# A residual, linear attention with its feed-forward, and the next feed, put into one stage over groups of four tiles; chunk attention's value matmuls wait for half a tile's probabilities

### Which function is being tuned?

```python
# depth 0: delta-rule chunk attention, then a six-layer local block; depth 1: this
def _L1_attn_ref(x, ln1_w, ln1_b, q_w, q_b, k_w, k_b, v_w, v_b, o_w, o_b, ln2_w, ln2_b, f1_w, f1_b, f2_w, f2_b):
    x_norm = _layer_norm(x, ln1_w, ln1_b)
    Q = jax.nn.elu(_linear(x_norm, q_w, q_b)) + 1.0          # F = 64 features
    K = jax.nn.elu(_linear(x_norm, k_w, k_b)) + 1.0
    V = _linear(x_norm, v_w, v_b)                            # D = 128
    attn = _causal_linear_attn(Q, K, V)
    x = x + _linear(attn, o_w, o_b)
    h = _layer_norm(x, ln2_w, ln2_b)
    h = jax.nn.gelu(_linear(h, f1_w, f1_b), approximate=False)   # 128 -> 512
    return x + _linear(h, f2_w, f2_b)

# _causal_linear_attn, one position:  KV += k v^T;  Ks += k;  out = (q KV) / (q . Ks + 1e-6)
...
h = _layernorm(x) * (1 + ca) + sa                 # depth 0
x = x + ga * _L0_attn_ref(h, ...)                 # chunks of 64: softmax(q k^T) v + 0.1 q M
h = _layernorm(x) * (1 + cb) + sb
x = x + gb * _L0_ffn_ref(h, ...)
...
h = _layernorm(x) * (1 + ca) + sa                 # depth 1, its own modulation
x = x + ga * _L1_attn_ref(h, ...)
h = _layernorm(x) * (1 + cb) + sb
x = x + gb * _L1_ffn_ref(h, ...)
```

### What was edited?

One stage, linear_block_stage, takes the place of three (residual_stage of res0, linear_attention_stage, feed_stage of feed1). It works on groups of four tiles: transposes, projections and elementwise operations are 512 columns wide or come in batches of four, and q and k are projected by one matmul. The state kv is kept for every tile, so the four additions of a group follow each other and do not overwrite. The layer norms are applied by ScalarE (scale and bias per row), also the two Relu halves of elu; GpSimd takes the modulations and the feed-forward's base sum; the gate ga of the feed-forward is folded into its second weights. The attention loop is skewed: in turn i VectorE adds the residual and takes statistics for group i+3, takes the statistics of h for group i+1, and PE projects group i. The layer norm, modulation and store of the feed follow each group's feed-forward output at once. All loops of the stage are unrolled. In chunk attention, each half of the values' matmuls waits for its own half of the copied probabilities.

```diff
--- before.py
+++ after.py
@@ -525,18 +525,18 @@
                         t = i - 3
                         if live(t):
-                            par, done, now, before = ring(t, 2), count(t, 2), count(t), count(t - 1)
+                            par, now, before = ring(t, 2), count(t), count(t - 1)
+                            copied = [count(t, 2, 1), count(t, 2, 2)]
                             loaded_ = loads(t, 32)
                             pe.wait_ge(S["const"], 48)
                             pe.wait_ge(v_loaded[par], loaded_)
-                            pe.wait_ge(S["pT_done"], done)
                             pe.wait_ge(S["mem_ready"], now)
                             wait(pe, S["att_done"], before)
                             wait(pe, S["x_done"], before)
                             wait(pe, S["attq_done"], count(i - 1) if isinstance(i, Tile) else min(i, TILES + LAST))
-                            for c in range(2):
-                                nc.tensor.matmul(o_ps[64 * c:64 * c + 64, 0, 128:256], att_q[:, ring(t, 4), 128 + 64 * c:192 + 64 * c], mem_t[:, par, c, :], start=True, stop=True)
                             for j in range(2):
+                                pe.wait_ge(S["pT_done"], copied[j])
+                                nc.tensor.matmul(o_ps[64 * j:64 * j + 64, 0, 128:256], att_q[:, ring(t, 4), 128 + 64 * j:192 + 64 * j], mem_t[:, par, j, :], start=True, stop=True)
                                 for hh in range(4):
                                     for gp in range(2):
                                         head, rows = 4 * (2 * j + gp) + hh, slice(64 * gp, 64 * gp + 64)
@@ -769,329 +769,361 @@
                     nc.vector.tensor_tensor(x4, x4, z[:, 4 * g:4 * g + 4, :], ALU.add).then_inc(added, 1)
@@ -769,329 +769,361 @@
-def linear_attention_stage(nc, xr, mods, W, tables):
...
+def linear_block_stage(nc, xr, mods, z, x_rows, W, tables):
...
+        live = lambda g: 0 <= g < NG
+        four = lambda a, g: a[:, 4 * g:4 * g + 4, :]
+        row4 = lambda a: a.rearrange("p (o d) -> p o d", o=1).to_broadcast([128, 4, 128])
+        vec4 = lambda k, i: mods[:, k:k + 1, i, :].to_broadcast([128, 4, 128])
+        cols = lambda j: slice(128 * j, 128 * j + 128)
+        delta = lambda j: p_kv[0:F, 129 * j:129 * j + 129] if j < 3 else p_kt[0:F, 256:385]
+        num = lambda j: p_n[:, j // 2, 129 * (j % 2):129 * (j % 2) + 129]
...
+                for g in range(NG):
+                    sp.wait_ge(S["z_done"], g + 1)
+                    r = 512 * g + g // 4 + 1
+                    sp.dma_start(x_rows[r:r + 512, :].rearrange("(t p) d -> p t d", p=128), four(z, g)).then_inc(stored[g % 2], 16)
+                for j in range(2):
+                    sp.wait_ge(stored[j], 16 * NG // 2)
...
             @block.tensor
             def _(pe):
+                pe.wait_ge(S["const"], ALL_CONST)
+                for i in range(NG + 2):
+                    t, w = i - 1, i - 2
+                    if live(i):
+                        pe.wait_ge(S["n2"], i + 1)
                         wait(pe, S["xT_done"], i)
+                        wait(pe, S["aT_done"], i - 2)
+                        for j in range(4):
+                            last = nc.tensor.transpose(p_t[:, cols(j)], xn[:, i % 2, j, :], ident[:, :])
+                        last.then_inc(S["xT_ps"], 1)
+                    if live(t):
+                        pe.wait_ge(S["feat"], 2 * t + 2)
+                        wait(pe, S["s_done"], t)
+                        for j in range(4):
+                            last = nc.tensor.matmul(p_s[:, cols(j)], kT[:, t % 2, cols(j)], qT[:, t % 2, cols(j)], start=True, stop=True)
+                        last.then_inc(S["s_ps"], 1)
+                        wait(pe, S["kt_done"], t)
+                        wait(pe, S["kv_done"], t)
+                        for j in range(4):
+                            last = nc.tensor.transpose(p_kt[:, F * j:F * j + F], kT[:, t % 2, cols(j)], ident[0:F, 0:F])
+                        last.then_inc(S["kt_ps"], 1)
+                    if live(w):
+                        pe.wait_ge(S["att_done"], w + 1)
+                        wait(pe, S["xT_done"], min(i + 1, NG))
+                        wait(pe, S["aT_done"], w)
+                        for j in range(4):
+                            last = nc.tensor.transpose(p_t[:, cols(j)], att[:, j, :], ident[:, :])
+                        last.then_inc(S["aT_ps"], 1)
+                    if live(i):
                         pe.wait_ge(S["xT_done"], i + 1)
+                        wait(pe, S["high_done"], i)
                         wait(pe, S["low_done"], i)
+                        nc.tensor.matmul(p_qk[:, :], w_qk[:, :], xnT[:, i % 2, :], start=True, stop=True).then_inc(S["qk_ps"], 1)
                         wait(pe, S["v_done"], i)
+                        wait(pe, S["mid_done"], i - 2)
+                        for j in range(4):
+                            last = nc.tensor.matmul(p_v[:, cols(j)], xnT[:, i % 2, cols(j)], w_v[:, :], start=True, stop=True)
+                        last.then_inc(S["v_ps"], 1)
+                    if live(t):
+                        pe.wait_ge(S["kt_done"], t + 1)
+                        pe.wait_ge(S["v_done"], t + 1)
+                        wait(pe, S["kv_done"], t)
+                        for j in range(4):
+                            last = nc.tensor.matmul(delta(j), k_tok[:, j, :], v1[:, t % 2, j, :], start=True, stop=True)
+                        last.then_inc(S["d_ps"], 1)
+                    if live(w):
+                        pe.wait_ge(S["aT_done"], w + 1)
+                        wait(pe, S["v_done"], min(i + 1, NG))
+                        wait(pe, S["mid_done"], w)
+                        for j in range(4):
+                            last = nc.tensor.matmul(p_v[:, cols(j)], attT[:, cols(j)], w_o[:, :], start=True, stop=True)
+                        last.then_inc(S["o_ps"], 1)
+                    if live(t):
+                        pe.wait_ge(S["s_done"], t + 1)
+                        pe.wait_ge(S["kv_done"], t + 1)
+                        wait(pe, S["att_done"], t)
+                        for j in range(4):
+                            nc.tensor.matmul(num(j), sT[:, cols(j)], v1[:, t % 2, j, :], start=True, stop=False)
+                            last = nc.tensor.matmul(num(j), qT[:, t % 2, cols(j)], kv[:, 4 * t + j, :], start=False, stop=True)
+                        last.then_inc(S["n_ps"], 1)
                 def transpose_group(g):
+                    pe.wait_ge(S["n3"], g + 1)
+                    pe.wait_ge(S["aT_done"], NG)
                     wait(pe, S["yT_done"], g)
                     for j in range(4):
+                        last = nc.tensor.transpose(p_t[:, cols(j)], y_n[:, g % 2, j, :], ident[:, :])
                     last.then_inc(S["yT_ps"], 1)
+                def down_group(g):
+                    pe.wait_ge(S["gelu"], 4 * g + 4)
+                    pe.wait_ge(S["gated"], 2)
+                    wait(pe, S["x_done"], g)
                     for j in range(4):
                         for c in range(4):
+                            last = nc.tensor.matmul(p_kv[:, cols(j)], g_T[:, g % 2, c, cols(j)], w_fg[:, g // 4, c, :], start=(c == 0), stop=(c == 3))
                     last.then_inc(S["down_ps"], 1)
+                transpose_group(0)
+                pe.wait_ge(S["mid_done"], NG)
+                pe.wait_ge(S["kv_done"], NG)
+                for g in range(NG):
                     pe.wait_ge(S["yT_done"], g + 1)
                     for c in range(4):
+                        wait(pe, S["gelu"], 4 * g - 3 + c)
+                        nc.tensor.matmul(p_up[c][:, :], w_f1[:, cols(c)], y_T[:, :], start=True, stop=True).then_inc(S["up_ps"], 1)
+                    if live(g + 1):
                         transpose_group(g + 1)
+                    if live(g - 1):
+                        down_group(g - 1)
+                down_group(NG - 1)
             @block.scalar
             def _(act):
+                act.wait_ge(S["const"], ALL_CONST)
+                act.wait_ge(S["negated"], 1)
+                def normalise(which, g, dst, src):
+                    for j in range(4):
+                        last = nc.scalar.activation(dst[:, j, :], src[:, j, :], ACT.Identity, bias=shift[:, which, g, j:j + 1], scale=rstd[:, which, g, j:j + 1])
+                    return last
+                for i in range(-3, NG + 2):
+                    t, w = i - 1, i - 2
+                    if live(i):
                         act.wait_ge(S["xT_ps"], i + 1)
                         wait(act, S["v_ps"], i - 1)
+                        nc.scalar.activation(xnT[:, i % 2, :], p_t[:, :], ACT.Identity, bias=ln[:, 1:2], scale=ln[:, 0:1]).then_inc(S["xT_done"], 1)
+                    if live(t):
+                        act.wait_ge(S["kt_ps"], t + 1)
+                        wait(act, S["d_ps"], t)
```

(176 more changed lines are left out.)

223 lines of the change are left out of this document (17 added, 206 removed).

### What does the profiler show before the change?

One profiled execution on the slowest core, in us unless ns is written; L12 is line 12 of the kernel. 1 busy time (PEld: TensorE's weight loads), 2 busy tenths in 40 slices (PEclk: granted clock), 3 DMA queues, 4 the chain that ended last, 5 costly groups with the idle time before them and its releaser, 6 DMA issues. The chain is left out here.

```text
span 5502.0 us, 216728 instructions
## 1 busy us (share of the span) xinstructions
PE 4777.1 (87%) x79168; PEld 3443.6 (63%) x79168; DVE 3958.7 (72%) x8670; ACT 3156.6 (57%) x6668; POOL 2667.5 (48%) x3821
## 2 busy tenths in 40 slices
PE   2567849999999999999999999999992874999997
PEld 2556636676767676767676767676761553666665
DVE  5984567777777777777777777777766446777775
ACT  1003526777767677777676777676761122776775
POOL 0013126666666666666666666666640002555552
PEclk6987979999999999999999999999995567999998
DMA  1000134545454545454545555554530002443442
GB/s 71 1 1 25 40 83 126 140 128 140 128 139 128 137 130 138 128 138 128 136 130 135 132 136 132 135 132 133 132 104 12 0 0 75 113 112 110 113 111 76
DMA packets 708749, 564.94 MB, mean 103 GB/s; under 512 B 227460, under 2 KB 633704, under 8 KB 707848
## 3 DMA queue, kind: packets, MB, share of 16 engines
q1 hardware_dynamic: 694920, 538.05, 36.9%
q10 hardware_dynamic: 13312, 22.02, 1.3%
HBM read 360.07 MB, written 200.02 MB: 102 GB/s over the span
## 5 line engine op out<-in xcount | busy, mean ns | idle before, releaser
L2078 POOL TENSOR_TENSOR L_qk<-L_cos_part,L_sin_part 128x512 f32<-128x512 f32 x896 | 1129.3, 1274 | 167.0 <-DVE L_sin_part L1963 166.6
L1748 ACT ACTIVATE L_squares<-L_ps_q 128x512 f32<-128x512 f32 x896 | 535.0, 597 | 973.3 <-PE L_ps_q L1500 967.1
L1500 PE MATMUL L_ps_q<-L_w_qkv,L_xT 128*128 128x512 f32 x1792 | 969.4, 623 | 23.7 <-DVE L_sin_part L1963 11.0
L2069 POOL TENSOR_TENSOR L_qk<-L_qk,L_rnorm 128x1024 f32<-128x1024 f32 (+1 forms) x512 | 864.9, 1689 | 20.7 <-POOL L_rnorm L2059 1.1
L1535 PEld LDWEIGHTS L_ps_t<-L_ident,L_qk 128*128 128x128 f32 x3584 | 445.6, 141 | 475.2 <-issue 373.1
L1962 DVE TENSOR_TENSOR L_cos_part<-L_ps_q,L_rot 128x512 f32<-128x512 f32 x896 | 609.4, 680 | 39.3 <-POOL L_rot L2088 34.4
L1963 DVE TENSOR_TENSOR L_sin_part<-L_ps_q,L_rot 128x512 f32<-128x512 f32 x896 | 609.5, 680 | 0.0
L1964 DVE TENSOR_REDUCE L_sumsq<-L_squares 128x8 f32<-128x512 f32 x896 | 605.0, 675 | 0.0
L2053 POOL TENSOR_TENSOR L_nw_a<-L_rnorm 128x32 f32<-128x32 f32 (+1 forms) x256 | 60.0, 234 | 1015.6 <-ACT L_rnorm L1778 1015.5
L1535 PE MATMUL L_ps_t<-L_ident,L_qk 128*128 128x128 f32 x3584 | 538.4, 273 | 3.6 <-POOL L_qk L2069 3.1
L1759 ACT ACTIVATE L_qkT<-L_ps_t 128x512 f32<-128x512 f32 x896 | 530.0, 591 | 13.6 <-PE L_ps_t L1535 13.5
(11 more groups left out here) (289 smaller groups left out, 9278.3 us busy)
## 6 DMA issues: line engine op xcount, KB each, us to landing
L_val<-v_rows SPq DMA_DIRECT2D x896, 260.0 KB, 3.8
v_rows<-L_val SPq DMA_DIRECT2D x384, 260.0 KB, 2.1
v_rows<-L_val SPq DMA_DIRECT2D x512, 65.0 KB, 2.0
L_rot_base<-in_rot SPq DMA_DIRECT2D x256, 128.0 KB, 2.1
v_rows<-L_val SPq DMA_DIRECT2D x128, 130.0 KB, 2.0
L_x_in<-x_rows SPq DMA_DIRECT2D x512, 32.0 KB, 1.7
mid_rows<-z SPq DMA_DIRECT2D x256, 64.0 KB, 1.6
L_f_in<-mid_rows SPq DMA_DIRECT2D x256, 64.0 KB, 2.0
```

Source lines behind the costliest of these rows:

```text
L1500: nc.tensor.matmul(ps_q[j % 2][:, :], xT[:, parity(t), :], w_qkv[:, 0:2, 256 * j:256 * j + 256], start=True, stop=True).then_inc(S["proj_p ...
L1748: nc.scalar.activation(squares[:, j % 2, :], ps_q[j % 2][:, :], ACT.Square).then_inc(S["sq_done"], 1)
L2069: nc.gpsimd.tensor_tensor(v, v, r, ALU.mult).then_inc(S["normed"], 1)
L2078: nc.gpsimd.tensor_tensor(qk[:, t % 2, h, s, :], cos_part[:, j % 2, :], sin_part[:, j % 2, :], ALU.add).then_inc(S["added"], 1)
```

### What were the times without the change?

| | |
|---|---|
| median of three runs | 5505.31 us (5503.09 to 5507.25) |
| the profiled execution's own time | 5503.74 us |
| its span | 5502.0 us |
| PE busy | 4777.1 us (87%) |
| DVE busy | 3958.7 us (72%) |
| ACT busy | 3156.6 us (57%) |
| POOL busy | 2667.5 us (48%) |

### What was predicted before the run?

The prediction took the border to be bound by waiting in each tile's round trip and by stages in which one engine works. 5505 us less 163 at the border and 8 in chunk attention gave 5334 us, range 5300 to 5375.

### Did it help?

New time over old: 0.970, so faster.

The kernel takes 5339.35 us after the change (5336.22 to 5342.36, four runs) against 5504.2 us before it (four runs; the table above has the first three), a ratio of 0.970 with a 95% interval of 0.9688 to 0.9711. The profiled execution has a span of 5336.1 us, 165.9 us less.

A forecast was written before the change was run, and what follows sets the result against it.

The forecast's parts named there:

- The loop, forecast at 152 us: Border's attention loop: eight groups at 17.5 us, 140 us, plus 12 us for the last two turns; TensorE at half clock.
- The feed-forward, forecast at 86 us: Border's feed-forward loop: keeps its pace, 77 us before, and takes 86 us with the second statistics.
- The contention between VectorE and GpSimd: The milder danger: VectorE and GpSimd slow each other, 10 to 30 us.
- the work moved off VectorE fits beside it: Border stage: every other engine's work taken over from VectorE fits beside VectorE's own.
- The preparation: Ahead of the border's attention loop: loads and first statistics, about 26 us.
- The last group's end: End of the border: the last group's norm, modulation, store and the barrier, 22 us.
- The stretch before: Border before the change, from the residual's start at 4151 us to the next local block at about 4600 us: 449 us.
- the border's gain: Border of the depths: 286 us after the change against 449 us before, 163 us saved.
- The halving: Chunk attention: perhaps half of the 16.0 us wait for the copied probabilities goes, 8 us.
- The other side: Border: turns do not overlap, a group takes 45 us in attention, 30 in feed-forward; kernel about 5660 us; slower 0.02.

### Why was the prediction right in its sum, and which terms of it were wrong?

The prediction was 5334 us (range 5300 to 5375); 5339.35 us was measured. The direction and the stage are right, and so is the reason for the larger part, the attention loop in groups. But terms of the sum missed by up to 36 us and cancelled each other: that the sum came within 5 us is luck.

**The main cause.** The kernel is faster because the linear block was rewritten: its attention loop works on groups of four tiles, with the layer norms' statistics inside its turns. The loop fell from 243.0 to 133.5 us, and the stretch ahead of it from 70.3 to 33.1 us. With residual and feed put back as stages of their own, and only the grouped block kept, the kernel took 5332.79 us, no more than the changed kernel: putting the stages together gives nothing in this kernel. In the windows of the two traces the feed's fusion even costs 9.3 us (27.7 us won at the end, 37.0 us lost in the feed-forward loop), and the residual's comes to nothing (7.1 us won, 7.2 us lost); the medians differ by 6.6 us. Inside the block three things changed together, and no run separates them: the width of the work, the unrolling, and the operations moved off VectorE (the Relu halves and the applied norm were 53.3 of the 124.01 us that it was busy in the old loop; ScalarE has them now). "The grouping" stands for all three here.

**The loop, forecast at 152 us, measured at 133.5.** The forecast left TensorE at the half clock, 1.2 GHz, where the old loop had it, and took 17.5 us a group. The clock rose: the granted clock is 0.76 over the new loop and 0.83 in its middle (4214.4 to 4261.4 us), where a turn takes 15.7 us. In the old loop TensorE was busy 188.01 of 243.0 us, in turns of 7 us with a gap of 1 to 1.3 us each, and stayed at 0.50 throughout. That these gaps held the clock down was shown by filling them: eight added transposes a turn in the old loop raised the clock to 0.97 for its last 154 us and made the kernel 31 us shorter, 5474.06 us. (The Trainium skill, "TensorE: Matmul & The Clock Gate", Part 1, says that the default state is throttled and activity releases it. The filled loop agrees, which rose from 0.50 to 0.97; the unfilled one, busy 188.01 of 243.0 us, was not released.) From these rows the gain of the loop, 109.5 us, splits roughly: the old loop at the full clock would take 34 turns of 5.35 us, 182 us (the filling lies inside the gaps), so the clock can give up to about 61 us, and the grouping the remaining 48. The split is an estimate, and it depends on the order. TensorE's 99.33 us of work at 0.76 in the new loop would be about 151 us at 0.50, near the forecast's 152; taken that way round the grouping gives about 92 us and the clock the last 18. The grouped loop still has a gap of 2.98 us in each turn, but long unbroken stretches of work between them; that these raise its clock is read from its trace, and no run tests it alone.

**What bounds the new loop.** The forecast had about 18 us of TensorE's work at the half clock beside 15 us of VectorE's; at the risen clock VectorE's is the longer, busy 43.07 of 47.0 us in the loop's middle (start and end, length, then busy us of TensorE, its weight loads, VectorE, ScalarE and GpSimd, and the granted clock):

```profile
4214.40:4261.40 47.00, 35.99 (x188) 27.63 (x188) 43.07 (x165) 20.17 (x42) 11.80 (x11) 0.83 0.00 1
```

With two of the three Newton steps of every inverse root left out, which took 16.0 us of work from VectorE in this loop, the loop took 118.8 us, 14.7 less, and the kernel 5306.73 us.

**The feed-forward, forecast at 86 us, measured at 122.2.** This is the step that failed. It began with a misreading: 77 us was taken for the whole old loop, from a window that began and ended inside it; the loop took 103.8 us, and of that VectorE worked 50.85 and TensorE 72.68 us. The prediction read the idle time of both engines as room for more work; it was waiting in a round trip, the down-projection waiting for the transposes, these for the norm, the norm for VectorE, and VectorE for the down-projection. The change adds the output's statistics, about 4 us a group undisturbed, just there, between the down-projection and the transposes on which TensorE's order makes the next down-projection wait. The sum treated them as work beside: it put 9 us for eight of them, 31 us of VectorE's work by its own price. The period went from about 15 to about 18 us. With the output's norm, modulation and store left to a stage of their own the same loop took 85.2 us, 10.5 us a group, at a clock of 0.94. So the rewritten feed-forward is faster than the old one (103.8 us) by itself, and what was fused into it cost 37.0 us; some 8 us of that are TensorE's work at the lower clock (74.36 us busy against 66.03). With the statistics kept and only the down-projection put before the transposes the loop took 103.5 us, and the kernel 5316.35 us.

**The contention between VectorE and GpSimd** was named as a danger of 10 to 30 us and left out of the sum, with the sentence that the work moved off VectorE fits beside it. It is real: beside a GpSimd operation of 1.27 us a VectorE step of 0.17 us takes 1.1 us. With GpSimd's five operations of the feed-forward cut to 8 columns the steps fell to 0.17 us, the loop lost 7.8 us and the end 3.8. Of the end's 3.8, 2.0 are GpSimd's own shorter operations, so the contention is worth about 9.6 us in this part of the kernel, an estimate from these rows; what it costs in the attention loop was not tried. (The Trainium skill, "SBUF — State Buffer", "Who interferes with whom", says that the two engines take a shared pair of ports as a lock for a whole instruction, VectorE when it runs in a two-port mode, or has two SBUF inputs while GpSimd reads SBUF. The rows agree for the step with two SBUF inputs (L78, held up) and for the addition that reads PSUM and SBUF (L1124), which keeps its 691 ns. The step with one SBUF input (L75) is held up too; that it runs in a two-port mode no row shows.)

**The other terms.** The preparation took 33.1 us (forecast 26), where ScalarE's first norm waits for the constants and steps are held up in the same way. The last group's end took 13.6 us (forecast 22). The stretch before was 458.0 us and not 449, as its end was read too early. So the border's gain was 155.6 us where 163 were forecast: +36.2 us in the feed-forward, -18.5 in the attention loop, +7.1 ahead of it and -8.4 at the end are 16.4 us, against the 9.0 us more there were to begin with. In chunk attention each half of the value matmuls now waits for its own half of the copies. That was forecast at 8 us, half of the 16.0 us of waiting for the copies. The half waits are worth 8 to 10 us in the traces (6 by the ratios to the kernel before on each chip): with this wait alone put back as it was, the kernel took 5349.01 us. The halving was a guess; the trace shows another 17.1 us of idle time before the same matmul, and of the 33.1 us in all 10.0 are left.

**The other side**, engines one after another and 5660 us, did not come; its mechanism, engines that wait for one another in turn, did in the feed-forward loop.

### What carries over to other kernels?

Before a loop's work is called free because an engine idles, ask what the engine waits for: where every engine of a loop idles, look for a ring of waits. A step put between its links can cost up to its full length, and the order of two independent pieces on one engine can be what closes it. Fusing a stage into such a loop can cost more (37.0 us) than it takes off the end (27.7 us); time the grouped loop and the fusion apart. Look also at the granted clock beside the busy share: short gaps in each turn can hold a loop at the half clock, and batching the work pays twice when the clock rises with it.

### What did the runs show of the hardware?

- A loop that kept TensorE busy 77% of the time, in turns of 7 us with a gap of 1.0 to 1.3 us in each, stayed at a granted clock of 0.50 for all its 243 us; added work in these gaps raised it to 0.97, at a moment that differs between executions (5458.64 to 5488.43 us for one program).
- The clock falls back inside the grouped loop: after a gap of 2.98 us behind VectorE's division TensorE's window of 4229.2 to 4236.0 us has 0.55, where the 8.4 us ahead of the gap had 0.98.

```profile
4217.90:4226.30 8.40, 7.65 (x49) 6.02 (x48) 7.68 (x32) 1.99 (x5) 0.00 (x0) 0.98 0.00 0
4229.20:4236.00 6.80, 6.74 (x26) 5.29 (x27) 6.02 (x22) 4.37 (x9) 3.19 (x3) 0.55 0.01 2
```

- A GpSimd elementwise operation of 1.27 us stretches a VectorE step on 128 x 4 elements from 0.17 to 1.1 us, six times its length. A wide addition of two SBUF operands (128 x 512, L1091) was stretched by about as many us, from 0.69 to 1.75 at most. Statistics of 0.28 us (L1051) are not stretched; the longest took 0.30 us.
